# One of a head's 64 row gathers moved from GpSimd's indirect transfers to SyncE's single-row transfers

## The chip, the core and the metric

The kernel runs on one core of a Trainium2 chip. The core has five engines that run side by side and meet at semaphores: TensorE (PE; its weight loads stand apart as PEld), VectorE (DVE), ScalarE (ACT), GpSimd (POOL) and SyncE (SP). SyncE and GpSimd issue transfers between the chip's memory and the on-chip tiles, which 16 DMA engines carry out. The metric is the device time of one execution of the whole program in microseconds (us); the kernel before takes 10427.66 us, the median of three runs.

## The reference

Sixteen graphs of 512 nodes with 128 features go through two layers, each a graph attention and a feed-forward part with a layer norm ahead and a residual around it. The first feed-forward part is a top-2 mixture of 8 experts. The second is an attention with 8 heads over keys and values that each node draws from a table of 16384 rows a head, and that is the part that the change touches:

```python
q = (x @ Wq).reshape(b, n, HEADS, DIM) * DIM ** (-0.5)
kv_scores, indices = _pk(x, Wq_pk, pk_keys)          # 16 best of 128 x 128 product keys, softmax
offsets = jnp.arange(HEADS, dtype=indices.dtype) * NUM_KV
ind = indices + offsets[None, None, :, None]
k = jnp.einsum('bnhk,bnhkd->bnhd', kv_scores, keys_table[ind])
v = jnp.einsum('bnhk,bnhkd->bnhd', kv_scores, values_table[ind])
sim = jnp.einsum('bihd,bjhd->bhij', q, k)
sim = jnp.where(causal, sim, neg)
attn = jax.nn.softmax(sim, axis=-1)
out = jnp.einsum('bhij,bjhd->bhid', attn, v)
```

For each graph and head, 512 nodes draw 16 rows each, 8192 rows of 256 numbers (key and value side by side, 1 KB). All is 32-bit float.

## The kernel before

A graph is a batch (b, 16 of them), its 512 nodes are 4 tiles (t) of 128 partitions, and H = 8 b + h counts the 128 heads. The program is written by hand, engine by engine; each engine has its own loop over batches, and semaphores with counted values are all that orders them.

In head H, VectorE finds the rows of the next head, tile by tile (`find`, in before up to L923): the 16 best of the product keys, and their row numbers into `row_i` (128 nodes x 16). GpSimd gathers (L266 to L277). One gather takes one column of `row_i`: for each of the 128 partitions one row of the table, 128 KB in all, into one of 64 slots of the tile `rows`. A head takes 4 tiles x 16 = 64 gathers, in rings of 8; ahead of each ring GpSimd waits for the row numbers (`row_ready`) and for TensorE to have used up the ring's slots one head earlier (`kv_group`). TensorE combines (`combine`, L401 to L412): for each of the 16 slots of a tile it multiplies a diagonal of the softmax weights, made by ScalarE (L607), with the gathered rows and adds up in one bank; it waits for a ring's 8 gathers by one semaphore (`row_in`). ScalarE copies the sum to `kv` (L613), and once all four tiles of a head are combined TensorE, VectorE and ScalarE do the head's attention (`attend`). Between the heads' tiles stand the steps of the next batch's graph attention and experts.

SyncE makes the plain transfers: the weights at the start, and for each batch the next adjacency matrix (1 MB, L230), the next x (256 KB, L233) and the store of y (256 KB, L238), after which it waits for the store to land (L240). VectorE's `move_stream` (L865) copies x into y once the previous store has landed, and so frees the tile of x.

The functions that the change touches follow, with the line numbers of the profile.

Of the kernel before, what the change touches and what calls it, by code (L numbers as in the profile page):

```python
# [9 lines left out]
U32 = mybir.dt.uint32  # L10
# [3 lines left out]
ds = bass.ds  # L14

P = 128
B, N, D = 16, 512, 128
NT = N // P
E, HID = 8, 256
HC = HID // P  # L20
NH, DK, NKEY = 8, 64, 128
TOPK = 16
NKV = NKEY * NKEY
# [10 lines left out]
GROUP = 8  # L34
GROUPS = TOPK // GROUP
RING = NT * GROUPS
HEADS = B * NH
HX = D + 2

def program(nc, x, adjT, wgT0, wgT1, wg0, wg1, ac0, ac1, gate_w, gate_b, w1, b1, w2, b2,
            wpkT, keysT, wq, table, wo, out):
    ctx = ExitStack()
    with ctx:
        def sb(name, shape, dt=F32):
            return ctx.enter_context(nc.sbuf_tensor(name, shape, dt))

        def sem(name):
            return ctx.enter_context(nc.semaphore(name))
# [68 lines left out]
        pick = sb("pick", [P, TOPK, NC])  # L118
        row_f = sb("row_f", [P, TOPK])
        row_i = sb("row_i", [P, 2, NT, TOPK], U32)  # L120
        wexp = sb("wexp", [P, 2, NT, TOPK])
        wsum = sb("wsum", [P, 2, NT])
        wrec = sb("wrec", [P, NT])
# [47 lines left out]
        sim_ready, sim_used = sem("sim_ready"), sem("sim_used")  # L171
        best_ready, wexp_ready, wgt_ready = sem("best_ready"), sem("wexp_ready"), sem("wgt_ready")
        row_ready = sem("row_ready")
        row_in = [sem(f"row_in{i}") for i in range(RING)]
        diag_ready, kv_group, kv_copied = sem("diag_ready"), sem("kv_group"), sem("kv_copied")
        kT_ready, kT_copied = sem("kT_ready"), sem("kT_copied")
# [40 lines left out]
        @block.sync  # L217
        def _(sp):
            sp.sem_inc(y_out, 1)
            sp.dma_start(xb[:, :, :], x_v[:, 0:NT, :]).then_inc(x_in, 16)  # L220
            for dst, src in graph_loads:
                sp.dma_start(dst, src).then_inc(graph_weights_in, 16)
            sp.dma_start(adj_sb[:, :, :], adj_v[:, 0:NT, :]).then_inc(adj_in, 16)
            for dst, src in weight_loads:
                sp.dma_start(dst, src).then_inc(weights_in, 16)

            def load_front(f):
                sp.wait_ge(adj_used, f)
                sp.sem_inc(turn_sp, 1)
                sp.dma_start(adj_sb[:, :, :], adj_v[:, ds(NT * f, NT), :]).then_inc(adj_in, 16)  # L230
                sp.wait_ge(xb_moved, f)
                sp.sem_inc(turn_sp, 1)
                sp.dma_start(xb[:, :, :], x_v[:, ds(NT * f, NT), :]).then_inc(x_in, 16)  # L233

            def store_y(b):
                sp.wait_ge(y_used, NH * (b + 1) + 1)
                sp.sem_inc(turn_sp, 1)
                sp.dma_start(out_v[:, ds(NT * b, NT), :], yb[:, :, :]).then_inc(y_out, 16)  # L238
                sp.wait_ge(y_out, 16 * (b + 1) + 1)
                sp.sem_inc(turn_sp, 1)  # L240

            with sp.Fori(0, B - 1) as b:
                load_front(b + 1)
                store_y(b)
            for t in range(NT):
                sp.wait_ge(y_used, B * NH + t + 1)
                sp.dma_start(out_v[:, NT * (B - 1) + t, :], yb[:, t, :]).then_inc(y_out, 16)
            sp.wait_ge(y_out, 16 * (B - 1 + NT) + 1)
# [3 lines left out]
        def _(pool):  # L252
# [10 lines left out]
            pool.wait_ge(made, 6)  # L263

            with pool.Fori(0, HEADS // 2) as i:  # L266
                for par in range(2):
                    H = 2 * i + par
                    for t in range(NT):
                        pool.wait_ge(row_ready, NT * H + t + 1)  # L270
                        for g in range(GROUPS):
                            ring = GROUPS * t + g

                            pool.wait_ge(kv_group, GROUPS * (NT * H + t) + g + 1)  # L274
                            pool.sem_inc(turn_pool, 1)
                            for k in range(GROUP):
                                pool.indirect_dma_start(  # L277
                                    rows[:, GROUP * ring + k, :], None, table,
                                    bass.IndirectOffsetOnAxis(
                                        ap=row_i[:, par, t, GROUP * g + k:GROUP * g + k + 1], axis=0),  # L280
                                ).then_inc(row_in[ring], 16)

        @block.tensor
        def _(pe):
# [115 lines left out]
            def combine(H, par, t):  # L401

                n = NT * H + t
                pe.wait_ge(kv_copied, n + 1)
                for k in range(TOPK):
                    slot = TOPK * t + k
                    if k % GROUP == 0:
                        pe.wait_ge(diag_ready, GROUPS * n + k // GROUP + 1)
                        pe.wait_ge(row_in[slot // GROUP], 16 * GROUP * (H + 1))
                    last = mm(kv_ps[:, 0:2 * D], diag[:, t % 2, k, :], rows[:, slot, :],  # L410
                              start=(k == 0), stop=(k == TOPK - 1))
                    if k % GROUP == GROUP - 1:  # L412
                        last.then_inc(kv_group, 1)
# [262 lines left out]
        def _(dve):  # L676
            V = nc.vector
# [189 lines left out]
            def find(H, h, par, t):  # L867
# [53 lines left out]
                c = mark(V.tensor_reduce(row_f[:, :], pick[:, :, :], AX.X, ALU.add))  # L921
                after(c)
                V.tensor_copy(row_i[:, par, t, :], row_f[:, :]).then_inc(row_ready, 1)  # L923

            def weigh(H, par):
                dve.wait_ge(wexp_ready, NT * (H + 1))
# [131 lines left out]
```

## Time and profile before

| what | value |
|---|---|
| time, median of three (lowest to highest) | 10427.66 us (10424.94 to 10431.9) |
| the profiled execution: its time, its span | 10429.71 us, 10427.7 us |
| mean granted TensorE clock | 0.855 |
| busy: PE, DVE, ACT, POOL | 71%, 53%, 39%, 75% of the span |
| gathers | 8192, of 946 ns (median) |
| DMA engines, mean rate | 107 GB/s |
| share of 16 DMA engines, gathers / SyncE's transfers | 35.1% / 0.9% |

The span runs from the program's first instruction to its last; the profiled execution's own time is 2 us longer. Busy time counts an engine's own work; the issuing of transfers and waiting on semaphores are not in it, so that an engine's idle time before an instruction is read together with what ended it. "issue" is idle time for which the profile shows no releaser. SPq and POOLq are the sequencers of SyncE and GpSimd.

### The profile page before, as it was taken

What the parts mean: (1) busy time and instruction counts of PE and PEld (TensorE: products, weight loads), DVE (VectorE), ACT (ScalarE), POOL (GpSimd) and SP (SyncE); (2) the same over time, 40 slices, a digit from 0 to 9 for tenths busy, and PEclk for the clock granted to TensorE, in tenths of its full rate; (3) what the DMA queues carried; (4) which work ended last, traced back from release to release, by engine and by line L of the source; (5) the groups of instructions that cost most, each with busy time, mean ns of one, the idle gap of its engine ahead of it and who ended that gap; (6) DMA issues with size and microseconds to landing.
All of it is one profiled execution on the core that took longest, in us unless ns stands there. A gap on an engine that the chain in (4) does not pass through costs nothing.

```text
span 10427.7 us, 113171 instructions
## 1 busy us (share of the span) xinstructions
PE 7437.1 (71%) x29040; PEld 5664.3 (54%) x29040; DVE 5537.6 (53%) x23699; ACT 4098.7 (39%) x12195; POOL 7779.9 (75%) x8202
## 2 busy tenths in 40 slices
PE   6777767677677777767767677676777767667666
PEld 4555555555555555555555555555555555555545
DVE  5555555555545555455555555555555555555543
ACT  3433433344343433434434344343443444334322
POOL 3777777777777777777777777777777777777777
PEclk7888888888888888888888888888888888888888
DMA  2333333333333333333333333333333333333333
GB/s 77 106 105 111 105 111 106 105 111 105 111 105 112 105 105 111 105 111 105 105 112 105 111 105 105 111 105 111 105 105 111 106 111 105 105 111 106 106 105 100
DMA packets 421130, 1111.26 MB, mean 107 GB/s; under 512 B 132628, under 2 KB 149524, under 8 KB 420117
## 3 DMA queue, kind: packets, MB, share of 16 engines
q0 software_dynamic: 393216, 1074.27, 35.1%
q1 hardware_dynamic: 27284, 29.64, 0.9%
q8 instruction: 268, 4.39, 0.2%
q14 instruction: 362, 2.96, 0.1%
HBM read 1099.19 MB, written 4.19 MB: 106 GB/s over the span
## 4 chain that ended last, share of the span: by engine, by line
POOL 68%; issue 23%; PE 5%; DVE 2%; ACT 1%; POOLq 1%; DMA 1%; SPq 0%; DVEq 0%; ACTq 0%
POOL rows L277 68%; PE bank L410 2%; DMA rows<-table,row_i 1%; PE bank L423 0%; POOLq L274 0%; PE bank L388 0%; PE bank L356 0%; ACT prob L620 0%; PE bank L327 0%; PE bank L346 0%; PE bank L398 0%; ACT diag L607 0%; DVE yb L951 0%; DVE nrow L935 0%; PE bank L435 0%
## 5 line engine op out<-in xcount | busy, mean ns | idle before, releaser
L277 POOL DMA_INDIRECT rows<-table,row_i x8192 | 7778.6, 950 | 2628.5 <-issue 2619.3
L410 PE MATMUL bank<-rows,diag 128*128 128x256 f32 x16384 | 4594.9, 446 | 1732.6 <-DMA rows<-table,row_i 1699.8
L410 PEld LDWEIGHTS bank<-rows,diag 128*128 128x128 f32 x16384 | 3713.4, 230 | 2579.1 <-issue 1715.6
L607 ACT ACTIVATE diag<-ident,wgt 128x128 f32<-128x128 f32 x8192 | 2441.1, 389 | 3.4 <-DVE wgt L929 3.4
L613 ACT ACTIVATE kv<-bank 128x256 f32<-128x256 f32 x512 | 196.0, 383 | 4719.5 <-PE bank L410 4719.2
L873 DVE MAX8 half<-bank 128x8 f32<-128x128 f32 x1024 | 254.2, 290 | 2347.0 <-PE bank L398 2334.9
L915 DVE TENSOR_TENSOR pick<-bank,pos 128x864 f32<-128x864 f32 x512 | 541.3, 1057 | 17.6
L918 DVE TENSOR_TENSOR pick<-pick,bank 128x864 f32<-128x864 f32 x512 | 539.4, 1053 | 17.8
L921 DVE TENSOR_REDUCE row_f<-pick 128x16 f32<-128x864 f32 x512 | 539.1, 1053 | 17.7
L423 PE MATMUL bank<-kT,qT 128*128 128x128 f32 (+3 forms) x1024 | 425.4, 501 | 166.8 <-DVE kT L947 166.8
L620 ACT ACTIVATE prob<-bank,nrow 128x128 f32<-128x128 f32 (+3 forms) x512 | 270.2, 528 | 641.4 <-DVE nrow L935 641.4
L951 DVE SCALAR_TENSOR_TENSOR yb<-bank,prec,yb 128x128 f32<-128x128 f32 x512 | 144.4, 344 | 681.7 <-issue 681.7
L927 DVE RECIPROCAL wrec<-wsum 128x4 f32<-128x4 f32 x128 | 22.7, 178 | 854.3 <-ACT wexp L598 853.9
L464 PE MATMUL bank<-probT,kv 128*128 128x512 f32 x1016 | 370.8, 516 | 111.1 <-DVE probT L940 111.1
L935 DVE TENSOR_REDUCE nrow<-bank 128x1 f32<-128x128 f32 (+3 forms) x512 | 251.7, 492 | 345.2 <-PE bank L426 345.2
L398 PE MATMUL bank<-pk_w,xs 128*128 128x256 f32 x1016 | 360.8, 440 | 87.9 <-DVE pick L918 87.2
L435 PE MATMUL bank<-ident,prob 128*128 128x128 f32 x1280 | 255.6, 299 | 165.8 <-ACT prob L620 160.8
L464 PEld LDWEIGHTS bank<-probT,kv 128*128 128x128 f32 x1016 | 213.2, 221 | 273.8 <-issue 242.4
L356 PE MATMUL bank<-w_sb,hid 128*128 128x128 f32 x2048 | 351.2, 294 | 0.0
L388 PE MATMUL bank<-xs,wq_sb 128*128 128x512 f32 x256 | 200.0, 874 | 197.1 <-DVE yb L951 153.7
L940 DVE COPY probT<-bank 128x128 f32<-128x128 f32 (+3 forms) x512 | 249.2, 487 | 157.3 <-PE bank L435 145.8
L356 PEld LDWEIGHTS bank<-w_sb,hid 128*128 128x128 f32 x2048 | 277.3, 190 | 100.9 <-issue 53.6
(131 smaller groups left out, 7886.1 us busy)
## 6 DMA issues: line engine op xcount, KB each, us to landing
rows<-table,row_i POOLq DMA_INDIRECT x8192
adj_sb<-adjT SPq DMA_DIRECT2D x16, 1024.0 KB
xb<-x_in SPq DMA_DIRECT2D x16, 256.0 KB, 2.9
out<-yb SPq DMA_DIRECT2D x15, 256.0 KB, 2.7
w_sb<-w SPq DMA_DIRECT2D x2, 1024.0 KB
rows<-wpkT SPq DMA_DIRECT2D x1, 512.0 KB
rows<-keysT SPq DMA_DIRECT2D x1, 512.0 KB
wq_sb<-wq SPq DMA_DIRECT2D x1, 512.0 KB
```

Source lines behind the costliest of these rows:

```text
L277: pool.indirect_dma_start(rows[:, GROUP * ring + k, :], None, table, bass.IndirectOffsetOnAxis(ap=row_i[:, par, t, GROUP * g + k:GROUP * g ...
L356: mm(o, hid[:, (HC * e + c) % 4, t * P:(t + 1) * P], w2_sb[:, e, c, :], start=(c == 0), stop=False)
L398: mm(sim_ps[:, 0:2 * NKEY], (xT if first else xs)[:, t * P:(t + 1) * P], pk_w[:, h * 2 * NKEY:(h + 1) * 2 * NKEY], start=True, stop=True). ...
L410: last = mm(kv_ps[:, 0:2 * D], diag[:, t % 2, k, :], rows[:, slot, :], start=(k == 0), stop=(k == TOPK - 1))
L423: mm(s_ps[it % 2][:, 0:(it + 1) * P], q, kT[:, 0:(it + 1) * P], start=True, stop=False, skip_group_check=True)
L435: last = nc.tensor.transpose(pT_ps[:, jt * P:(jt + 1) * P], prob[:, it % 2, jt * P:(jt + 1) * P], ident[:, :])
L464: last = mm(qoy_ps[:, jt * P:N], kv[:, par, jt, D:2 * D], probT[:, jt, jt * P:N], start=(jt == 0), stop=(jt == NT - 1), skip_group_check=True)
L607: last = A(diag[:, t % 2, k, :], ident[:, :], ACT.Copy, scale=wgt[:, par, t, k:k + 1])
L620: A(prob[:, it % 2, 0:w], s_ps[it % 2][:, 0:w], ACT.Exp, bias=nrow[:, it:it + 1], accum_out=psum_row[:, it:it + 1]).then_inc(p_ready, 1)
L915: c = mark(V.tensor_tensor(pick[:, :, :], iota_ps.unsqueeze(1).to_broadcast(shape), pos[:, :].unsqueeze(2).to_broadcast(shape), ALU.is_equal))
L918: V.tensor_tensor(pick[:, :, :], pick[:, :, :], cand[:, 1, :].unsqueeze(1).to_broadcast(shape), ALU.mult).then_inc(sim_used, 1)
L921: c = mark(V.tensor_reduce(row_f[:, :], pick[:, :, :], AX.X, ALU.add))
```

## The change

The gather of slot 31 (tile 1, its 16th row: `SPT, SPK = 1, 15`) is taken from GpSimd in every head but the first. SyncE makes it instead, as 128 transfers of one row (1 KB) into one partition each. As SyncE takes addresses from registers, VectorE transposes the 128 x 32 row numbers of tiles 0 and 1 in blocks of 32 x 32 after tile 1's `find`, so that the column's 128 numbers lie in four partitions of the new tile `sp_index` (double-buffered by head). SyncE loads 32 of them into 32 registers, issues 32 transfers, and does so four times (quarters). Ahead of the first quarter it waits for the index (`sp_index_ready`) and for TensorE to have used up the slot (`kv_group`). TensorE waits for all 128 rows (`sp_row_in`) ahead of slot 31's matmul, beside its wait for the 7 gathers of that ring. In a batch's last head the store of y stands between SyncE's third and fourth quarter, and SyncE no longer waits for the store to land; the loads of adjacency and x are at the head of its loop. GpSimd's first two heads are taken out of its loop, since the first has all 64 gathers.

```diff
@@ -34,6 +34,9 @@
 GROUP = 8
 GROUPS = TOPK // GROUP
 RING = NT * GROUPS
+SPT, SPK = 1, TOPK - 1
+SP_RING = GROUPS * SPT + SPK // GROUP
+SP_ROWS = 16 * P
 HEADS = B * NH
 HX = D + 2
@@ -118,6 +121,7 @@
         pick = sb("pick", [P, TOPK, NC])
         row_f = sb("row_f", [P, TOPK])
         row_i = sb("row_i", [P, 2, NT, TOPK], U32)
+        sp_index = sb("sp_index", [P, 2, 2 * TOPK], U32)
         wexp = sb("wexp", [P, 2, NT, TOPK])
         wsum = sb("wsum", [P, 2, NT])
         wrec = sb("wrec", [P, NT])
@@ -171,6 +175,7 @@
         sim_ready, sim_used = sem("sim_ready"), sem("sim_used")
         best_ready, wexp_ready, wgt_ready = sem("best_ready"), sem("wexp_ready"), sem("wgt_ready")
         row_ready = sem("row_ready")
+        sp_index_ready, sp_index_used, sp_row_in = sem("sp_index_ready"), sem("sp_index_used"), sem("sp_row_in")
         row_in = [sem(f"row_in{i}") for i in range(RING)]
         diag_ready, kv_group, kv_copied = sem("diag_ready"), sem("kv_group"), sem("kv_copied")
         kT_ready, kT_copied = sem("kT_ready"), sem("kT_copied")
@@ -217,6 +222,8 @@
         @block.sync
         def _(sp):
             sp.sem_inc(y_out, 1)
+            sp.sem_inc(sp_row_in, 1)
+            sp.sem_inc(sp_index_used, 3)
             sp.dma_start(xb[:, :, :], x_v[:, 0:NT, :]).then_inc(x_in, 16)
             for dst, src in graph_loads:
                 sp.dma_start(dst, src).then_inc(graph_weights_in, 16)
@@ -224,10 +231,12 @@
             for dst, src in weight_loads:
                 sp.dma_start(dst, src).then_inc(weights_in, 16)
-            def load_front(f):
+            def load_adj(f):
                 sp.wait_ge(adj_used, f)
                 sp.sem_inc(turn_sp, 1)
                 sp.dma_start(adj_sb[:, :, :], adj_v[:, ds(NT * f, NT), :]).then_inc(adj_in, 16)
+            def load_x(f):
                 sp.wait_ge(xb_moved, f)
                 sp.sem_inc(turn_sp, 1)
                 sp.dma_start(xb[:, :, :], x_v[:, ds(NT * f, NT), :]).then_inc(x_in, 16)
@@ -236,12 +245,37 @@
                 sp.wait_ge(y_used, NH * (b + 1) + 1)
                 sp.sem_inc(turn_sp, 1)
                 sp.dma_start(out_v[:, ds(NT * b, NT), :], yb[:, :, :]).then_inc(y_out, 16)
-                sp.wait_ge(y_out, 16 * (b + 1) + 1)
-                sp.sem_inc(turn_sp, 1)
+            def fetch_rows(H, par, quarters):
+                for q in quarters:
+                    if q == 0:
+                        sp.wait_ge(sp_index_ready, H + 1)
+                        sp.sem_inc(turn_sp, 1)
+                        sp.wait_ge(kv_group, GROUPS * (NT * H + SPT) + SPK // GROUP + 1)
+                        sp.sem_inc(turn_sp, 1)
+                    at = 32 * q + TOPK * SPT + SPK
+                    _, index = nc.values_load_multi_w_load_instructions(
+                        sp_index[at:at + 1, par, :], engines=[mybir.EngineType.SP], min_val=0,
+                        max_val=NH * NKV - 1,
+                        skip_runtime_bounds_check_because="a row number is a head's offset plus two key numbers under 128")
+                    if q == 3:
+                        sp.sem_inc(sp_index_used, 1)
+                    for r in range(32):
+                        p = 32 * q + r
+                        sp.dma_start(rows[p:p + 1, TOPK * SPT + SPK, :], table[ds(index[r], 1), :])\
+                            .then_inc(sp_row_in, 16)
             with sp.Fori(0, B - 1) as b:
-                load_front(b + 1)
-                store_y(b)
+                load_adj(b + 1)
+                load_x(b + 1)
+                for h in range(NH):
+                    fetch_rows(NH * b + h + 1, (h + 1) % 2, (0, 1, 2))
+                    if h == NH - 1:
+                        store_y(b)
+                    fetch_rows(NH * b + h + 1, (h + 1) % 2, (3,))
+            for h in range(NH - 1):
+                fetch_rows(NH * (B - 1) + h + 1, (h + 1) % 2, (0, 1, 2, 3))
             for t in range(NT):
                 sp.wait_ge(y_used, B * NH + t + 1)
                 sp.dma_start(out_v[:, NT * (B - 1) + t, :], yb[:, t, :]).then_inc(y_out, 16)
@@ -263,22 +297,27 @@
             pool.wait_ge(made, 6)
-            with pool.Fori(0, HEADS // 2) as i:
+            def gather(H, par, all_rows):
+                for t in range(NT):
+                    pool.wait_ge(row_ready, NT * H + t + 1)
+                    for g in range(GROUPS):
+                        ring = GROUPS * t + g
+                        pool.wait_ge(kv_group, GROUPS * (NT * H + t) + g + 1)
+                        pool.sem_inc(turn_pool, 1)
+                        for k in range(GROUP - 1 if ring == SP_RING and not all_rows else GROUP):
+                            pool.indirect_dma_start(
+                                rows[:, GROUP * ring + k, :], None, table,
+                                bass.IndirectOffsetOnAxis(
+                                    ap=row_i[:, par, t, GROUP * g + k:GROUP * g + k + 1], axis=0),
+                            ).then_inc(row_in[ring], 16)
+            gather(0, 0, True)
+            gather(1, 1, False)
+            with pool.Fori(1, HEADS // 2) as i:
                 for par in range(2):
-                    H = 2 * i + par
-                    for t in range(NT):
-                        pool.wait_ge(row_ready, NT * H + t + 1)
-                        for g in range(GROUPS):
-                            ring = GROUPS * t + g
-                            pool.wait_ge(kv_group, GROUPS * (NT * H + t) + g + 1)
-                            pool.sem_inc(turn_pool, 1)
-                            for k in range(GROUP):
-                                pool.indirect_dma_start(
-                                    rows[:, GROUP * ring + k, :], None, table,
-                                    bass.IndirectOffsetOnAxis(
-                                        ap=row_i[:, par, t, GROUP * g + k:GROUP * g + k + 1], axis=0),
-                                ).then_inc(row_in[ring], 16)
+                    gather(2 * i + par, par, False)
         @block.tensor
@@ -406,7 +445,13 @@
                     slot = TOPK * t + k
                     if k % GROUP == 0:
                         pe.wait_ge(diag_ready, GROUPS * n + k // GROUP + 1)
-                        pe.wait_ge(row_in[slot // GROUP], 16 * GROUP * (H + 1))
+                        ring = slot // GROUP
+                        if ring == SP_RING:
+                            pe.wait_ge(row_in[ring], 16 * (GROUP - 1) * (H + 1) + 16)
+                        else:
+                            pe.wait_ge(row_in[ring], 16 * GROUP * (H + 1))
+                    if slot == TOPK * SPT + SPK:
+                        pe.wait_ge(sp_row_in, SP_ROWS * H + 1)
                     last = mm(kv_ps[:, 0:2 * D], diag[:, t % 2, k, :], rows[:, slot, :],
                               start=(k == 0), stop=(k == TOPK - 1))
                     if k % GROUP == GROUP - 1:
@@ -921,6 +966,13 @@
                 c = mark(V.tensor_reduce(row_f[:, :], pick[:, :, :], AX.X, ALU.add))
                 after(c)
                 V.tensor_copy(row_i[:, par, t, :], row_f[:, :]).then_inc(row_ready, 1)
+                if t == SPT:
+                    dve.wait_ge(row_ready, n + 1)
+                    dve.sem_inc(turn_dve, 1)
+                    dve.wait_ge(sp_index_used, H + 1)
+                    V.transpose(sp_index[:, par, :], row_i[:, par, 0:2, :].rearrange("p a b -> p (a b)"))\
+                        .then_inc(sp_index_ready, 1)
             def weigh(H, par):
                 dve.wait_ge(wexp_ready, NT * (H + 1))
```

On GpSimd, the rows of tile 1 in the loop before (L274 is the wait and count of a ring, `x7` the rest of its gathers):

```order
L274 ISA [waits row_ready]
L277 DMA rows<-table,row_i 128x256 [waits kv_group]
L277 DMA rows<-table,row_i 128x256 x7
L274 REGISTER_ALU
L277 DMA rows<-table,row_i 128x256 [waits kv_group]
L277 DMA rows<-table,row_i 128x256 x7
L270 REGISTER_ALU
```

And the same place in the changed kernel:

```order
L306 ISA [waits row_ready]
L309 DMA rows<-table,row_i 128x256 [waits kv_group]
L309 DMA rows<-table,row_i 128x256 x7
L306 REGISTER_ALU
L309 DMA rows<-table,row_i 128x256 [waits kv_group]
L309 DMA rows<-table,row_i 128x256 x6
L302 REGISTER_ALU
```

```order
L230 ISA [waits adj_used]
L230 DMA adj_sb<-adjT 128x4x512
L233 ISA [waits xb_moved]
L233 DMA xb<-x_in 128x4x128
L236 ISA
L238 ISA [waits y_used]
L238 DMA out<-yb 128x4x128
L239 ISA
L242 REGISTER_ALU [waits y_out]
L242 COMPARE_AND_BRANCH
```

And the beginning of its loop in the changed kernel:

```order
L237 ISA [waits adj_used]
L237 DMA adj_sb<-adjT 128x4x512
L242 ISA [waits xb_moved]
L242 DMA xb<-x_in 128x4x128
L253 ISA
L255 ISA [waits sp_index_ready]
L258 TENSOR_LOAD sp_index [waits kv_group]
L266 ISA
L266 DMA rows<-table 1x256
L266 ISA
L266 DMA rows<-table 1x256
```

Behind the two loads now stand, for each of 8 heads, four register loads (TENSOR_LOAD), each with 32 pairs of a register operation and a one-row transfer behind it.

## Rows read from the trace of the kernel before

**Rows 1.** Page, part 1: busy us, share of the span, instructions.

```profile
PE 7437.1 (71%) x29040; PEld 5664.3 (54%) x29040; DVE 5537.6 (53%) x23699; ACT 4098.7 (39%) x12195; POOL 7779.9 (75%) x8202
```

**Rows 2.** Page, part 4: the chain that ended last, by engine.

```profile
POOL 68%; issue 23%; PE 5%; DVE 2%; ACT 1%; POOLq 1%; DMA 1%; SPq 0%; DVEq 0%; ACTq 0%
```

**Rows 3.** Gather line L277: ns min/median/max, first and last start; idle us, times.

```profile
L277 POOL DMA_INDIRECT rows<-table,row_i x8192: 942/946/1881, 135.4 to 10408.2; - x200
...
  issue: 2619.3, 8162
  PE bank L410: 7.6, 25
  DVE row_i L923: 1.5, 5
```

**Rows 4.** Timeline of GpSimd, 804 to 806: start us, us [idle before].

```profile
804.12 0.95 POOL L277 DMA_INDIRECT rows<-table,row_i  x1 [0.30 <-issue]
805.37 0.95 POOL L277 DMA_INDIRECT rows<-table,row_i  x1 [0.30 <-issue]
```

**Rows 5.** Page, part 5, combine matmuls: busy us, mean ns, idle before.

```profile
L410 PE MATMUL bank<-rows,diag 128*128 128x256 f32 x16384 | 4594.9, 446 | 1732.6 <-DMA rows<-table,row_i 1699.8
```

**Rows 6.** Line L233, SyncE loads x: ns min/median/max, first and last start.

```profile
L233 SPq FUSED_REGOPS  x15: 37/37/43, 168.8 to 9163.0; - x15
L233 SPq MOVE xb<-x_in x15: 29/29/29, 168.9 to 9163.1; - x15
L233 SPq DMA_DIRECT2D xb<-x_in x15: 372/373/394, 168.9 to 9163.1; - x15
...
DMA to landing us min/median/max: 2.7/2.9/3.3
```

**Rows 7.** Timeline of SyncE at the start: start us, us.

```profile
6.62 0.34 SPq L225 DMA_DIRECT2D gb_sb<-gate_b  x1
7.01 0.68 SPq L225 DMA_DIRECT2D b_sb<-b  x2
...
7.40 0.28 SPq L225 DMA_DIRECT2D b_sb<-b  x1
```

**Rows 8.** Tile b_sb: ns min/median/max of its two loads.

```profile
L225 SPq DMA_DIRECT2D b_sb<-b x2: 279/316/354, 7.0 to 7.4; - x2
```

**Rows 9.** Tile ac_sb, two 1 KB loads of SyncE.

```profile
L222 SPq DMA_DIRECT2D ac_sb<-ac x2: 432/432/432, 2.3 to 2.8; - x2
...
DMA to landing us min/median/max: 1.9/2.0/2.0
```

**Rows 10.** Line L230, register operation ahead of the adjacency load.

```profile
L230 SPq FUSED_REGOPS  x15: 51/51/52, 110.2 to 9153.1; - x15
```

**Rows 11.** Lines L755 and L553: reads of one accumulated value a partition.

```profile
L755 DVE DVE_READ_ACCUMULATOR2_ANT colmax<- x64: 75/76/82, 19.0 to 9214.3; 128x1 f32 x64
...
L553 ACT ACTIVATION_READ_ACCUMULATOR att<-att,ncolmax x64: 186/189/192, 21.6 to 9235.8; 128x1 f32 x64
```

**Rows 12.** Timeline of TensorE: combines of tile 1, two successive heads.

```profile
4270.74 7.07 PE L410 MATMUL bank<-rows,diag 128*128 128x256 f32 x32
...
4348.28 7.11 PE L410 MATMUL bank<-rows,diag 128*128 128x256 f32 x32
```

**Rows 13.** Timeline of VectorE: row numbers of the next head's tile 1.

```profile
4279.34 0.17 DVE L923 CAST row_i<-row_f 128x16 uint32<-128x16 f32 x1
```

**Rows 14.** Timeline of SyncE at the end of a batch.

```profile
800.17 0.41 SPq L238 DMA_DIRECT2D out<-yb  x1
...
813.72 0.37 SPq L233 DMA_DIRECT2D xb<-x_in  x1
```

**Rows 15.** Timeline of VectorE: first use of the loaded x.

```profile
821.92 0.87 DVE L723 BATCH_NORM_STATS2 stats<-xb 128x6 f32<-128x128 f32 x4
```

**Rows 16.** Waits of SyncE: us in total, times, longest.

```profile
SPq L240 <- DMA out<-yb: 34.7, 15, 2.8
```

**Rows 17.** Windows: busy us (x) by engine, PEclk, DMA share, GB/s.

```profile
803.00:808.00 5.00, 5.00 (x15) 3.70 (x15) 3.12 (x22) 4.14 (x14) 3.78 (x5) 0.63 0.83 271
```

## The prediction

> **What bounds the kernel now.** First the busy shares, then the chain that ended last, then the gather line. GpSimd has the largest busy share, 75% [rows 1]; the reader should not stop there, since 25% seems free. The chain of waits closes that gap: 68% of it is the gather line itself and 23% is "issue", time in which the engine waited for nothing the profile shows [rows 2]. The gather line says whose issue time it is: 8192 gathers, of which 8162 are preceded by an idle stretch put down to issue (2619.3 us in all), while TensorE held GpSimd back for 7.6 us and VectorE for 1.5 us [rows 3]. So GpSimd goes from one gather to the next without a real wait, from 135.4 to 10408.2 us. That is (10408.2 - 135.4) / 8191 = 1.2542 us a gather, and 64 of them make a head's period of 80.27 us. The timeline shows the same step, 0.95 us of work and 0.30 of issue [rows 4]. TensorE is downstream: it waits 1699.8 us for gathered rows [rows 5], 13.3 us in each of 128 heads, and that is its reserve.
>
> **What leaves GpSimd.** From head 1 on, one gather of 64 goes: 127 gathers by 1.2542 us = 159.3 us. All of it lies on the path that sets the end, because nothing stands beside a gather on its engine and its two waits are far from deciding: GpSimd was held by others for 9 us in 10,270. The new period would be 63 x 1.2542 = 79.01 us, if whoever makes the 64th gather keeps up.
>
> **What SyncE gets.** SyncE now has, for each head, four loads of 32 registers and 128 times a register operation and a transfer. The trace of before has SyncE transfers with an address from a register: each shows up as a register operation (37 ns), a move (29 ns) and the issue (373 ns, for 128 partitions) [rows 6]. Single-partition transfers stand only in the start-up, with constant addresses: 344 ns for the 1x8 bias, and 279 ns for the second of the two b_sb loads, the 1x1024 one [rows 7, 8]. Start-up transfers follow each other with some 0.04 us between (6.62 + 0.34 to 7.01; 7.01 + 0.35 to 7.40) [rows 7, 8]. I take 0.04 after each of the three instructions:
> low, 37 + 29 + 220 + 120 = 0.406 us (220 is an estimate: 279 less the 59 ns by which the loop's 373 lies under the start-up's 432 [rows 6, 9]), 52.0 us a head;
> taken, 37 + 29 + 279 + 120 = 0.465 us, 59.5 us a head, since a row of 1 KB on one partition has least in common with a 128-partition tile;
> high, 37 + 29 + 373 + 120 = 0.559 us, 71.6 us a head.
>
> **The register loads.** No row shows SyncE reading a tile into registers. The nearest below is one sequencer instruction that writes a few registers, 51 ns [rows 10]; 32 registers at no more than a few such would be 0.3 us, 1.3 us a head. The nearest rows of one value read out of an engine are VectorE's accumulator read, 76 ns, and ScalarE's, 189 ns [rows 11]. If 32 words are read one after another, that is 2.43 or 6.05 us a load, 9.7 or 24.2 us a head. I take 9.7, because a sequencer reading a word on its own chip is nearer to the plain read than to one at the end of ScalarE's pipeline; this is the weakest term of the sum.
> Two places of the Trainium skill pull in opposite directions here. "Runtime: NRT & Kernel Launch", section "Instruction fetch mechanics", puts a register load at about 200 ns a register even in bulk; by it a head's loads would be 128 x 0.2 = 25.6 us, an estimate. "DMA: Bandwidth & Descriptors", section "Latency and other measured facts", gives a floor of about 600 ns for such a load; four at the floor would be 2.4 us. No run here shows either so far.
>
> **SyncE's loop.** SyncE may start a head's row transfers only when TensorE has used up the slot (kv_group of tile 1, second half) and the index is there; TensorE uses the slot again one head later. In one head the combine of tile 1 ends at 4270.74 + 7.07 = 4277.8 us and VectorE's row numbers are done at 4279.5, so the two starting conditions come together; the next head's combine ends at 4355.4 [rows 12, 13]. So there is a closed loop: SyncE's work, the last row's landing (2.0 us for a 1 KB load [rows 9]), TensorE's last matmul (446 ns [rows 5]) and a wake-up of 0.3 us (GpSimd's idle before a gather [rows 4]). Loop = 59.5 + 9.7 + 2.75 = 71.9 us taken; 52.0 + 1.3 + 2.75 = 56 at the low ends; 71.6 + 24.2 + 2.75 = 98.5 at the high ends. Under 79.01 it hides entirely behind GpSimd; above 80.27 it sets a pace slower than before. With 0.465 us a row the border lies at (79.01 - 59.5 - 2.75) / 4 = 4.2 us a load, 131 ns a register, close to the middle of 76 and 189. That is why the chances below are near even.
>
> **The other edits.** VectorE gains a wait on its own cast and a 128x32 transpose a head, some 0.2 to 0.4 us (the 128x16 cast on the same tile takes 0.17 [rows 13]); it idles 47% of the span and GpSimd waited 1.5 us for it, so I cost this at nothing; without that cover it is 127 x 0.4 = 51 us at most. SyncE's other transfers stand in the same queue now. After batch b's last index SyncE makes three quarters, stores y, makes the last quarter (17 us), and only then loads adjacency and x. In before the store goes out at 800.17 us and x is loaded at 813.72 [rows 14]; now x comes after about 800.2 + 17 + 1.5 = 819 us and lands 2.9 later [rows 6], at 822, where VectorE takes its statistics at 821.92 [rows 15]. This is level, at worst a few us on VectorE in each of 15 batches, which GpSimd does not feel: it waited 1.5 us for row numbers in the whole run [rows 3]. The wait for the store that SyncE gives up was 34.7 us in all, off the path [rows 16]. GpSimd's unrolled first two heads change nothing at 1.25 us a gather.
>
> **Sum.** The profiled execution took 10429.7 us (span 10427.7); 10429.7 - 159.3 = 10270.4. The median of the three is 2 us lower than the profiled execution, so I say 10268.
>
> **Rivals.**
> First, SyncE becomes the bound. For it: 128 issues alone take 60 of 79 us, and a loop in which the next head starts only when the last is used up has no second buffer. Against it: only the upper part of the bracket gets there. With ScalarE's 189 ns a register the loop is 59.5 + 24.2 + 2.75 = 86.5 us; TensorE waits for the last slot of tile 1, everything downstream is paced by it, and the time is 10427.7 + 127 x (86.5 - 80.27) = 11220. It decides from a loop of 80.27 us on, 4.5 us a load. With both high ends, 98.5 us, it would be 12740. By the Runtime page's 200 ns the loop is 87.9 and the time 11400, an estimate; it would be the same mechanism. In this case GpSimd shows waits for TensorE and SyncE none.
> Second, no change: the loop lies between 80.1 and 80.4 us, and the bound only changes its name; 10410 to 10445.
> Third, the gathers themselves get slower, because 128 small transfers a head run on the same DMA engines. It cancels the gain from 1.2542 x 64/63 - 1.2542 = 0.020 us a gather on; with 0.04 us it is 10268 + 8065 x 0.04 = 10590, slower. Against it: while the 1 MB adjacency load took the DMA engines to a share of 0.83, the gathers still came every 1.25 us at 0.94 to 0.95 [rows 4, 17].
>
> **Chances and range.** Forecast 0.55, with a range of its own from 10255 to 10300. SyncE as the bound 0.36, spread from 10450 to 12700 with most of it under 11400. No change 0.06. Slower gathers 0.03. From no change counted as within 0.2% (about 21 us, what a measurement of this kernel can tell): faster 0.55, same 0.06, slower 0.39. The range runs from 10250 to 11250, to the first rival's own figure; some 0.17 lies beyond it, nearly all above.
>
> **What would show it.** Right: 8065 gathers, still 1.25 us apart, a span near 10268, SyncE waiting some 7 us a head for TensorE's kv_group before a load. The transfer row should read near 0.28 us, the four loads near 2.4 us each. Wrong: gathers preceded by idle time that TensorE ended, TensorE waiting for table rows from SyncE's queue in each head, register loads above 4.5 us or transfer steps above 0.56 us. A gather median above 0.97 us would speak for the third rival.

## The result and the profile after

The changed kernel takes 10270.06 us (median of four runs, 10266.06 to 10272.25) beside 10427.51 us before, a ratio of 0.9849 with a 95% interval of 0.9836 to 0.9861. The forecast was 10268. The profiled execution took 10269.66 us, its span is 159.8 us shorter than before.

The page of the changed kernel (head, busy shares, chain by engine) and its gather line, which answer to [rows 1 to 3]:

```profile
span 10267.9 us, 163257 instructions
PE 7364.3 (72%) x29040; PEld 5620.2 (55%) x29040; DVE 5564.4 (54%) x23827; ACT 4097.5 (40%) x12195; POOL 7658.0 (75%) x8075
POOL 67%; issue 23%; PE 5%; DVE 3%; POOLq 1%; ACT 1%; DMA 0%; SPq 0%; DVEq 0%; ACTq 0%
...
L309 POOL DMA_INDIRECT rows<-table,row_i x8065: 942/946/1892, 136.0 to 10249.6; - x197
  issue: 2448.7, 8034
  DVE row_i L968: 138.8, 17
  PE bank L455: 4.3, 14
```

The picture is the one of before, 127 gathers shorter: 8065 gathers, each of 946 ns, from 136.0 to 10249.6 us, again (10249.6 - 136.0) / 8064 = 1.2542 us apart. GpSimd's gathers and their issue gaps are still 90% of the chain. (The 138.8 us of waiting for row numbers hold the 133.9 us ahead of the first gather; before, these stood under "issue".)

SyncE's new work is the part that no row of before showed. Its register loads and row transfers (ns min/median/max), and its waits in this kernel (us in total, times, longest):

```profile
L258 SPq TENSOR_LOAD <-sp_index x508: 2127/2227/2905, 181.6 to 10185.6; - x170
...
L266 SPq FUSED_REGOPS  x16256: 37/37/42, 183.8 to 10200.9; - x199
L266 SPq MOVE rows<-table x16256: 29/29/38, 183.9 to 10201.0; - x199
L266 SPq DMA_DIRECT2D rows<-table x16256: 224/225/306, 183.9 to 10201.0; - x199
...
SPq L254 <- DVE sp_index L974: 1802.3, 124, 26.5
SPq L246 <- DVE yb L1003: 130.7, 15, 10.4
SPq L256 <- PE bank L455: 56.2, 20, 5.1
```

A load of 32 registers takes 2.23 us, 70 ns a register. The timeline has 11 row transfers in a row in one entry, and so gives the step from one row to the next:

```profile
4222.11 4.28 SPq L266 DMA_DIRECT2D rows<-table  x11
```

(4.28 - 0.225) / 10 = 0.406 us a row. From a head's first load to its last transfer SyncE works 62.3 us (median over the trace), and then it waits, 14.2 us a head, until VectorE's index is there (L254); only in 20 heads does it wait on for TensorE's slot behind that (L256). How far apart the two are is taken up below. TensorE shows no wait for SyncE's rows at all.

### The profile page after: what moved, and what is told of

Its sections match the earlier page's. It is cut to its first block, busy times and chain, and to the rows that moved or that the text cites. A ratio compares the mean times of both kernels' runs of the same rounds, so it can differ in the third digit from the quotient of the medians.

```text
span 10267.9 us, 163257 instructions
## 1 busy us (share of the span) xinstructions
PE 7364.3 (72%) x29040; PEld 5620.2 (55%) x29040; DVE 5564.4 (54%) x23827; ACT 4097.5 (40%) x12195; POOL 7658.0 (75%) x8075
## 4 chain that ended last, share of the span: by engine, by line
POOL 67%; issue 23%; PE 5%; DVE 3%; POOLq 1%; ACT 1%; DMA 0%; SPq 0%; DVEq 0%; ACTq 0%
POOL rows L309 67%; PE bank L455 2%; PE bank L468 0%; PE bank L395 0%; DMA rows<-table,row_i 0%; PE bank L385 0%; PE bank L397 0%; POOLq L306 0%; PE bank L366 0%; DVE pick L960 0%; DVE pick L963 0%; DVE row_f L966 0%; PE bank L427 0%; PE bank L437 0%; PE bank L471 0%
## 5 line engine op out<-in xcount | busy, mean ns | idle before, releaser
L309 POOL DMA_INDIRECT rows<-table,row_i x8065 | 7656.7, 949 | 2591.7 <-issue 2448.7
L455 PE MATMUL bank<-rows,diag 128*128 128x256 f32 x16384 | 4501.7, 440 | 1612.6 <-DMA rows<-table,row_i 1605.2
L455 PEld LDWEIGHTS bank<-rows,diag 128*128 128x128 f32 x16384 | 3655.7, 226 | 2425.4 <-issue 1616.3
```

Of the source, the lines that this page charges most:

```text
L309: pool.indirect_dma_start(rows[:, GROUP * ring + k, :], None, table, bass.IndirectOffsetOnAxis(ap=row_i[:, par, t, GROUP * g + k:GROUP * g ...
```

## The experiments

The base is the changed kernel where nothing else is said. Ratios are to the kernel before on the same chip. The diffs show the lines that matter; `...` marks lines left out.

**SyncE's part without GpSimd's.** GpSimd makes all 64 gathers, SyncE its rows into a tile that nobody reads:

```diff
-                        for k in range(GROUP - 1 if ring == SP_RING and not all_rows else GROUP):
+                        for k in range(GROUP):
...
-                        sp.dma_start(rows[p:p + 1, TOPK * SPT + SPK, :], table[ds(index[r], 1), :])
+                        sp.dma_start(spare[p:p + 1, :], table[ds(index[r], 1), :])
```

> GpSimd makes all 64 gathers again, and SyncE makes its 128 one-row transfers a head as well, into a spare tile that nobody reads (TensorE still waits for them). Theory (the whole gain is the gather that GpSimd no longer makes; SyncE's 62 us a head and its small transfers cost nothing): the time of before, 10427 us within 10 us, gathers 946 ns and 1.254 us apart. Rival (the small transfers or VectorE's transpose slow the gathers, and part of the gain of 159 us was lost to that): slower than before, by 8 us for each ns a gather gets longer.

Measured: 10421.36 us, ratio 0.9993 (0.9984 to 1.0003). GpSimd's line in this run:

```profile
L310 POOL DMA_INDIRECT rows<-table,row_i x8192: 942/946/1910, 135.7 to 10407.1; - x200
```

The gathers are as long as in [rows 3] and end at the same time. 16256 small transfers, VectorE's transpose and TensorE's added wait cost nothing that can be measured; the interval reaches from 17 us faster to 3 us slower. This kernel also has the new order of SyncE's loads and GpSimd's unrolled heads, so these change nothing either.

**GpSimd's part without SyncE's.** Slot 31 keeps old rows; the transpose, SyncE's rows and TensorE's wait for them are left out:

```diff
-                    fetch_rows(NH * b + h + 1, (h + 1) % 2, (0, 1, 2))
...
-                    fetch_rows(NH * b + h + 1, (h + 1) % 2, (3,))
...
-                    if slot == TOPK * SPT + SPK:
-                        pe.wait_ge(sp_row_in, SP_ROWS * H + 1)
```

> GpSimd makes 63 gathers a head, and nobody makes the 64th: slot 31 keeps the rows of the first head, the transpose, SyncE's row transfers and TensorE's wait for them are left out. Theory: the time of the changed kernel, 10268 to 10270 us within 10 us, since SyncE's part is hidden. Rival (SyncE's part costs something on the path, lost within the gain): below 10255 us.

Measured: 10271.92 us, 0.9849 (0.9833 to 0.9866), the changed kernel's own ratio. The two halves add up: all of the gain is the gather that GpSimd no longer makes.

**Longer loops on SyncE.** 24, 48 and 64 more rows a head into a spare tile, for which TensorE waits as well. The closed loop of the prediction is SyncE's work on a head, the landing of its last row, TensorE's use of it and the release of the slot, behind which SyncE may start the next head; the runs make it longer step by step. The diff is that of 48:

```diff
-SP_ROWS = 16 * P
+EXTRA = 48
+SP_ROWS = 16 * (P + EXTRA)
...
+                    for r in range(min(32, max(0, EXTRA - 32 * q))):
+                        p = 32 * q + r
+                        sp.dma_start(spare[p:p + 1, :], table[ds(index[r], 1), :]).then_inc(sp_row_in, 16)
```

> The changed kernel with 24 more one-row transfers a head, issued ahead of the first quarter's rows into a spare tile, and TensorE waits for them too. At 0.408 us a row SyncE works 62.3 + 9.8 = 72.1 us a head, a closed loop of 74.9 us with 2.75 us of landing, matmul and wake-up. Theory (only a loop longer than GpSimd's 79.0 us costs anything): the time of the changed kernel, 10270 us within 15. Rival (SyncE starts late where VectorE's index is late, so the loop's jitter of some 10 us a head already shows at 75 us): 10300 us or more.

> The changed kernel with 64 more one-row transfers a head (32 ahead of each of the first two quarters, into a spare tile, TensorE waits for them too). SyncE works 62.3 + 26.1 = 88.4 us, the loop is 91.2 us and longer than GpSimd's 79.0. Theory of the closed loop: 10268 + 127 x (91.2 - 79.0) = 11820 us within 100, GpSimd waiting for TensorE, TensorE for SyncE's rows. Rival (some of SyncE's work overlaps the wait, since the index and the slot are ready before TensorE is done with the head): under 11300 us.

> The changed kernel with 48 more one-row transfers a head (32 ahead of the first quarter, 16 ahead of the second, into a spare tile; TensorE waits for them). The runs with 24 and 64 showed 0.318 us for such an added row (its address is already in the register), so SyncE works 62.3 + 15.3 = 77.6 us and the loop is 77.6 + 2.7 = 80.3 us, 1.3 us over GpSimd's 79.0 and level with the 80.27 of the kernel before. Theory of the closed loop: 10270 + 127 x 1.3 + up to 40 for the stores between = 10435 to 10475 us, the time of before within 0.5%, but with TensorE waiting for SyncE's rows. Rival (a gradual loss from 75 us on, by late starts): 10500 us or more.

| rows added | SyncE's work, median | start to next start, median | measured | ratio (interval) |
|---|---|---|---|---|
| 0 | 62.3 us | 78.7 us | 10270.06 us | 0.9849 (0.9836 to 0.9861) |
| 24 | 70.1 us | 78.5 us | 10271.83 us | 0.9850 (0.9833 to 0.9866) |
| 48 | 78.0 us | 80.8 us | 10573.2 us | 1.0141 (1.0124 to 1.0158) |
| 64 | 83.2 us | 85.9 us | 11187.13 us | 1.0728 (1.0706 to 1.0749) |

The waits in the run of 24, then in that of 48 (with VectorE's wait for x), then in that of 64:

```profile
PE bank L460 <- DMA rows<-table: 40.5, 22, 5.6
SPq L256 <- DVE sp_index L979: 937.4, 103, 18.0
```

```profile
PE bank L460 <- DMA rows<-table: 1799.0, 117, 31.1
SPq L258 <- PE bank L460: 232.3, 97, 2.8
SPq L256 <- DVE sp_index L979: 97.5, 16, 10.8
...
DVE stats L773 <- DMA xb<-x_in: 233.5, 15, 18.0
```

```profile
PE bank L460 <- DMA rows<-table: 2519.4, 126, 37.0
POOL rows L314 <- DVE row_i L973: 923.8, 332, 133.2
SPq L258 <- PE bank L460: 246.0, 111, 2.8
```

With 24 rows SyncE still waits for VectorE's index and the time does not move: its loop would be 70.1 + 2.7 = 72.8 us, under 79.0. With 64 the loop is closed: TensorE waits for SyncE in 126 heads, SyncE for TensorE in 111, and the median start-to-start less SyncE's work, 85.9 - 83.2 = 2.7 us, stands for the landing, the last matmul and the wake-up together (2.75 in the prediction; the three were not measured apart). The loop gives 10270 + 127 x (85.9 - 79.0) = 11150, and 11187 was measured. The expectation of 11820 missed in one term. Of two rows with the same index, the added one and the one behind it, the second has no register operation, since the offset is already in a register, and costs less,

```profile
4200.14 3.72 SPq L271 DMA_DIRECT2D rows<-table  x12
```

(3.72 - 0.225) / 11 = 0.318 us instead of 0.406. The measured time lies in the range of the expectation's rival (under 11300, as some of SyncE's work would overlap the wait), but the 2.7 us leave no such overlap.

The run of 48 missed too, upwards, and its time too is one that its rival named (10500 or more, by late starts). Its loop of 80.8 us gives 10500, and 10573 was measured. In the trace six of a batch's eight heads take 80.7 us from start to start, SyncE's work and 2.7 us, so that the loop is closed in them. The two around a batch's end take 84, 6 to 7 us in each of 15 batches, some 100 us in all, which is more than what is missing. One of the two holds the issues of the store, the adjacency and x and the step back to the loop's head, at which SyncE shows no instruction for some 2.6 us. In the other SyncE does start late, as the rival has it: VectorE gets x late (233.5 us of waiting in 15 batches, 76.2 in the changed kernel), and SyncE waits 97.5 us in 16 heads for its index. Where between a loop of 72.8 and one of 80.8 us the loss begins, no run of this series shows; these stops come on top, so it will be a little under 79.

**The store behind all four quarters.**

```diff
-                    fetch_rows(NH * b + h + 1, (h + 1) % 2, (0, 1, 2))
-                    if h == NH - 1:
-                        store_y(b)
-                    fetch_rows(NH * b + h + 1, (h + 1) % 2, (3,))
+                    fetch_rows(NH * b + h + 1, (h + 1) % 2, (0, 1, 2, 3))
+                    if h == NH - 1:
+                        store_y(b)
```

> The changed kernel with the store of y behind all four quarters of a batch's last head instead of ahead of the fourth. Theory (SyncE has some 16 us of idle time a head, and GpSimd does not feel a late x or store): 10270 us within 10. Rival (the split of the quarters is needed, since VectorE's copy waits for the store and x comes later): slower by up to 15 us in each of 15 batches, 10350 to 10500 us.

Measured: 10269.22 us, 0.9850 (0.9834 to 0.9866). At 62 us of work a head, it makes no difference to the time where the store stands. It does to x: with no quarter in between, x is issued 6.4 us behind the store instead of 20.4 (medians over the batches), and VectorE waits for it once:

```profile
DVE stats L767 <- DMA xb<-x_in: 1.4, 1, 1.4
```

In the changed kernel it waits 76.2 us, as shown below.

**Half a gather.** The 7 gathers of the shared ring take 64 partitions each; the rows of the other 64 partitions are left out, and the slots keep older ones there:

```diff
+                            m = 64 if not all_rows and ring == SP_RING else P
-                                rows[:, GROUP * ring + k, :], None, table,
+                                rows[0:m, GROUP * ring + k, :], None, table,
...
```

> The changed kernel in which the 7 gathers of the ring that SyncE shares take 64 partitions instead of 128 (the rows of the other 64 partitions in these 7 slots are left out: they stay as they were). It asks what GpSimd's 0.95 us of a gather are paid for. If they are paid by the gather: 10270 us. If they are paid by the row: 7 x 0.47 us a head less, 127 x 3.3 = 420 us less, 9850 us, and SyncE could take rows from GpSimd in smaller portions than a whole gather. In between, the share of each follows from the gather's own length at 64 partitions.

Measured: 10232.09 us, 0.9814 (0.9797 to 0.9830), 38 us less than the changed kernel. On GpSimd's timeline the first two of these rows have 128 partitions, the last two 64:

```profile
4181.50 0.94 POOL L310 DMA_INDIRECT rows<-table,row_i  x1 [0.30 <-issue]
4182.74 0.95 POOL L310 DMA_INDIRECT rows<-table,row_i  x1 [0.30 <-issue]
4184.00 0.90 POOL L310 DMA_INDIRECT rows<-table,row_i  x1 [0.30 <-issue]
4185.20 0.91 POOL L310 DMA_INDIRECT rows<-table,row_i  x1 [0.30 <-issue]
```

Half the rows save 0.045 us of 1.25: 127 x 7 x 0.045 = 40 us, beside the 38 measured. Between 64 and 128 rows a gather is paid for by the instruction, hardly by the row. So SyncE gains something only for whole gathers, and a second one needs 128 more rows.

**No register operation on SyncE.** VectorE multiplies the row numbers by 1024 ahead of the transpose, and the transfers address byte views of table and tile:

```diff
+                    c = mark(V.tensor_scalar(sp_bytes[:, :], row_i[:, par, 0:2, :].rearrange("p a b -> p (a b)"),
+                                             float(ROW_BYTES), None, ALU.mult))
...
-                        sp.dma_start(rows[p:p + 1, TOPK * SPT + SPK, :], table[ds(index[r], 1), :])
+                        sp.dma_start(rows_bytes[p:p + 1, ds(ROW_BYTES * (TOPK * SPT + SPK), ROW_BYTES)],
+                                     table_bytes[:, ds(index[r], ROW_BYTES)])
```

> The changed kernel with row numbers turned into byte offsets by VectorE (one more 128x32 operation a head, ahead of the transpose), and the transfers written on byte views, so that SyncE's register operation per row goes. SyncE's work falls from 62.3 to 128 x 0.318 + 4 x 2.2 = 49.5 us a head. Theory (GpSimd sets the pace, SyncE's work is hidden): 10270 us within 10, SyncE idle for some 29 us a head instead of 16. Rival (some of SyncE's 62 us was on the path): below 10255 us.

Measured: 10288.70 us on a chip where the kernel before takes 10447.63, so the ratio is what compares: 0.9849 (0.9832 to 0.9865), the same as the changed kernel. SyncE's rows in this run, and its wait:

```profile
L272 SPq MOVE rows<-table x16256: 29/29/42, 184.2 to 10189.3; - x199
L272 SPq DMA_DIRECT2D rows<-table x16256: 224/225/353, 184.3 to 10189.3; - x199
...
SPq L260 <- DVE sp_index L983: 3106.9, 127, 37.5
```

The register operation is gone, SyncE works 50.8 us a head and waits 24.5 for the index instead of 14.2. All that it saved became waiting.

**Two gathers, with ScalarE's queue as a third.** GpSimd makes 62 gathers, without those of slots 30 and 31. SyncE makes 176, 184 or 192 of their 256 rows, and ScalarE issues the other 80, 72 or 64 ahead of its copies of tiles 2 and 3, all with byte offsets as in the run before. TensorE waits for all 256 ahead of slot 30. The form is that of 80:

```diff
+            ACT_PARTS = {2: [(0, 0, 32)], 3: [(1, 0, 32), (2, 0, 16)]}
...
+                        if more:
+                            act_fetch(H + 1, (h + 1) % 2, t)
                         copy_kv(H, h % 2, t)
```

> Two of the 64 gathers leave GpSimd (slots 30 and 31), with byte offsets as above: SyncE makes 176 of the 256 rows, ScalarE's queue the other 80, in front of its copies of kv of tiles 2 and 3. GpSimd's period is 62 x 1.2542 = 77.8 us. SyncE works 176 x 0.318 + 12.1 = 68.1 us, a loop of 70.8. ScalarE works 32 us a head and gets 80 x 0.318 + 5.5 = 31 us more, where it now waits for TensorE. Theory (both queues stay hidden, so another 127 x 1.254 us goes): 10270 - 159 = 10111 us within 20. Rival (ScalarE's copies and diagonals come late and TensorE's reserve of 12 us a head is used up): 10180 us or more, with TensorE waiting for ScalarE.

> The same with 64 rows made by ScalarE's queue and 192 by SyncE: ScalarE 64 x 0.318 + 4.4 = 24.8 us more a head, SyncE 192 x 0.318 + 13.3 = 74.4 us, a loop of 77.1 us, 0.7 us under GpSimd's 77.8. Theory of the closed loop, with what the run of 48 added rows lost at a batch's end (some 5 us in each of 15): 10111 us plus 50 to 120, so 10160 to 10230, later than with 80 rows. Rival (ScalarE is the tighter of the two): faster than with 80 rows.

> The kernel of two gathers with 72 rows on ScalarE's queue (32 ahead of the kv copy of tile 2, 40 ahead of that of tile 3) and 184 on SyncE's. ScalarE's idle time there is 11.8 and 16.8 us (medians), the portions take about 12.4 and 15.5; SyncE's loop is 58.5 + 12.8 + 2.7 = 74.0 us of 77.8. Theory (the run with 80 lost by ScalarE's copy of tile 3, the one with 64 by SyncE's loop of 77 us): between them and under both, 0.985 to 0.998 of the time of before. Rival (ScalarE's portions cost by their presence, not by their length): 1.000 or more.

Measured: with 80 rows 0.0007 over the kernel before (1.0007, 0.9997 to 1.0016), with 72 0.9982 (0.9972 to 0.9991), with 64 1.0115 (1.0098 to 1.0132). None comes near the changed kernel. What waits with 80 rows, then with 64:

```profile
ACT kv L691 <- issue: 3290.9, 238, 19.6
DVE wrec L1018 <- ACT wexp L656: 1465.2, 127, 18.2
PE bank L474 <- ACT kv L691: 1007.3, 101, 14.2
PE bank L468 <- DMA rows<-table: 112.9, 33, 9.1
```

```profile
PE bank L468 <- DMA rows<-table: 1018.7, 112, 19.0
PE bank L474 <- ACT kv L691: 393.0, 101, 6.9
```

With 80, TensorE waits 1007.3 us for ScalarE's copies, which stand behind the transfers in ScalarE's own order, against 53.3 us in the changed kernel. With 64, it waits mostly for SyncE's rows: SyncE works 76.3 us a head (74.4 were expected), and with 2.7 us its loop of 79.0 no longer fits into the 77.8 of 62 gathers. With 72 there is some of both. The expectation for 80 rows missed, as it counted ScalarE's idle time over a head, not where it lies. In the changed kernel ScalarE idles 11.8 and 16.8 us (medians) ahead of the copies of tiles 2 and 3, in a batch's first head only 8.9 and 12.5; the portions issued there take some 12.5 and 19. Those for 64 and 72 had the order right, but 64 came out 3% above its figure, and 72 at the upper edge of its range (0.985 to 0.998).

**The same without ScalarE's rows.** The 80 rows are left out, all else as in the run of 80:

```diff
-                for q, lo, hi in ACT_PARTS.get(t, ()):
-                    ...
-SP_ROWS = 16 * 2 * P
+SP_ROWS = 16 * (2 * P - 80)
```

> The kernel of two gathers with ScalarE's 80 rows a head left out (those cells of slot 30 keep older rows): GpSimd makes 62 gathers, SyncE its 176 rows. If ScalarE's issuing is what ate the second gather's gain: 0.970 of the time of before, about 10110 us on a chip where that takes 10428. If SyncE's longer loop (70.8 us) or the two-slot wait did it: no better than 0.985.

Measured: 10111.20 us, 0.9695 (0.9679 to 0.9712). Each gather taken from GpSimd is worth 159 us as long as whoever takes it is hidden, and ScalarE's part (its register loads, its transfers and the waits for them, which this run leaves out together) ate the gain of both. In the trace the loss is uneven: with ScalarE's rows the head in which the next batch's graph attention begins, a batch's first, takes 96.3 us from SyncE's start to its next, without them 82.5; that is 14 us in 15 batches, 207 of the 334 us between the two profiled spans (10445.9 and 10111.7). A version with fewer rows for ScalarE in that head was not tried. No variant was found that is faster than the changed kernel and leaves no rows out.

## Why the prediction held, and the steps that missed

What bounds the kernel, and what leaves: 127 x 1.2542 = 159.3 us were forecast, 157.5 is the difference of the medians, 159.8 that of the spans. The runs with only SyncE's part and with only GpSimd's part show that there is nothing else in it that can be measured.

What SyncE gets: 0.465 us a row was taken, 0.406 is what it takes. The issue of a single-partition row is 225 ns, which is the low end (220), taken from how the loop's issues lie under those of the start-up [rows 6, 9]; the start-up's 279 [rows 8] was the wrong one of the two to trust. The term that failed in size is thus the row, 59.5 us a head forecast, 52.0 measured. The error went the safe way: a row cheaper than forecast only adds margin.

The register loads: 2.43 us was taken from VectorE's accumulator read [rows 11], 2.23 us measured, 70 ns a register. That the two are so near is luck, as the prediction had no row for it, and a load is not priced by the register alone: in the runs with three takers 8 registers take 0.85 us, 16 take 1.28, 24 take 1.76 and 32 take 2.23 (medians; the 8 on ScalarE), some 0.4 us a load and 57 ns a register. By the rule of the Trainium skill's page "Runtime: NRT & Kernel Launch", section "Instruction fetch mechanics", it would have been 200 ns a register, an estimate of 25.6 us a head; here, from on-chip memory, four loads are 8.9 us, and the measurement decides. The floor of 600 ns from the Trainium skill's page "DMA: Bandwidth & Descriptors", section "Latency and other measured facts", is not contradicted, as the shortest load here, of 8 registers, took 0.85 us; 32 registers are well above it.

SyncE's loop: 71.9 us was forecast and it would be 62.3 + 2.7 = 65 if it were closed. It is not closed, and here a step of the prediction was wrong: it named TensorE's release of the slot as what SyncE waits for, some 7 us a head. In the changed kernel VectorE's index ends the wait: 1802.3 us there and 56.2 for TensorE. But these two numbers make the step look worse than it is. SyncE waits for the index first, and a slot that comes free meanwhile shows no wait. In one head TensorE's combine of tile 1 and VectorE's transpose are these:

```profile
4284.81 7.07 PE L455 MATMUL bank<-rows,diag 128*128 128x256 f32 x32
...
4293.72 0.21 DVE L974 STREAM_TRANSPOSE sp_index<-row_i 128x32 uint32<-128x32 uint32 x1 [0.23 <-DVE row_i L968]
```

The slot is free at 4291.88 and the index there at 4293.93, 2.0 us later; that is also the median over the heads, and in 106 of 127 the index is the later of the two. By the ends of the combines SyncE would still have waited some 1620 us for the slot alone, an estimate. So the two conditions do come together, as the prediction said, and its own rows had the index 1.7 us behind the slot, 4279.5 to 4277.8 [rows 12, 13]; it named the earlier one. It made no difference to the time, since both are hidden.

The first rival, SyncE as the bound, did not happen, but its mechanism is real: the runs of 48 and 64 rows have it, with the 2.7 us that close the loop as worked out. The distance to it was larger than the even chances said: 65 us against 79.0, so 14 us of margin instead of 7.

The other edits: x was expected to be issued 18.5 us behind the store and to land 2.9 us later, level with its use. It is issued 20.4 us behind it and takes 6.6 (medians), and VectorE waits for it where before it hardly did. The longer landing goes with adjacency (1 MB), which is now issued 0.7 us ahead of x and was 10.2 ahead before; that it is the cause was not tested apart. The load of x and VectorE's wait in the changed kernel, and the transpose with its wait:

```profile
DMA to landing us min/median/max: 2.8/6.6/7.7
...
DVE stats L768 <- DMA xb<-x_in: 76.2, 15, 7.1
...
L974 DVE STREAM_TRANSPOSE sp_index<-row_i x128: 210/211/214, 143.5 to 10135.0; 128x32 uint32<-128x32 uint32 x128
...
  DVE row_i L968: 27.5, 121
```

The step that had x level with its use was thus off by 5 us in each of 15 batches. These are the few us that were conceded, and GpSimd does not feel them: the run with the store at the end is without these waits and takes the same time. The third rival fell with the gathers' 946 ns.

## What to carry to other kernels

Where an engine issues without a pause, the gain of taking an instruction from it is its whole step, issue gap included (1.254 us here, not 0.95). Whether it can be had is a question of the taker: write down its work a period and the closed loop it stands in, and compare that with the new period, with stops at batch ends on top. An engine with idle time is a taker only where the work fits into the idle time that stands there, ahead of nothing that others wait for: here SyncE's 62 us a head were free, ScalarE's 32 for 80 rows were not. And where an engine waits for two things in a row, the profile puts the whole wait down to the first if that comes last; when the other was ready has to be read from the end of the work that releases it.

## What the runs showed of the hardware

- An indirect gather of 64 rows costs GpSimd 0.902 us, one of 128 rows 0.946; the other 0.30 us of its step are the same.
- A one-row transfer of 1 KB takes SyncE 0.406 us with a row number in a register, and 0.318 us where the register holds the byte offset; the difference is a fused register operation of 37 ns and its gaps.
- Loading registers from a tile on the chip takes 2.23 us for 32 on SyncE, 1.76 for 24, 1.28 for 16, and 0.85 for 8 on ScalarE.
- 16256 one-row transfers beside 8192 gathers left the gathers at 946 ns.
